# The first block of each head's attention scores: one fp32 matmul or three fp32r products

## The edit

The first block becomes three fp32r matmuls of 128 columns, from the split parts that the other blocks use. `k_first` and its copy on GpSimd are gone; a buffer `warm` of zeros takes its place in the matmuls that run ahead of the first data. `q_cos` of head s waits for `q_lo` of the head before it, which is the other reader of `rope_cos`, and no longer for scores.

```diff
-        k_first = sb("k_first", [P, BATCH, P])
+        warm = sb("warm", [P, P])
...
-                        if i == 0:
-                            nc.tensor.matmul(sc_bank[0][:, 0:P], rope_cos[:, 0:P], k_first[:, t, :],
-                                             start=True, stop=True)
-                            continue
-                        keys = slice(t * SEQ + (i - 1) * P, t * SEQ + (i + 1) * P)
-                        mm = three(sc_bank[p][:, (i % 2) * 2 * P:(i % 2 + 1) * 2 * P], (q_hi[:, tok(i)], q_lo[:, tok(i)]),
+                        w = P if i == 0 else 2 * P
+                        keys = slice(t * SEQ + (i + 1) * P - w, t * SEQ + (i + 1) * P)
+                        mm = three(sc_bank[p][:, (i % 2) * 2 * P:(i % 2) * 2 * P + w], (q_hi[:, tok(i)], q_lo[:, tok(i)]),
                                    (k_hi[:, keys], k_lo[:, keys]), True, True)
                     mm.then_inc(scores_done, 1)
...
-                nc.gpsimd.tensor_tensor(k_lo[:, cols(t)], k_rot[:, :], f32(k_hi[:, cols(t)]), ALU.subtract)
-                nc.gpsimd.tensor_copy(k_first[:, t, :], k_rot[:, 0:P]).then_inc(k_lo_ready, 1)
+                nc.gpsimd.tensor_tensor(k_lo[:, cols(t)], k_rot[:, :], f32(k_hi[:, cols(t)]), ALU.subtract)\
+                    .then_inc(k_lo_ready, 1)
...
             def q_cos(s):
                 dve.wait_ge(q_swapped, s + 1)
-                wait(dve, scores_done, 2 * s - 1)
+                wait(dve, q_lo_ready, s)
                 TT(rope_cos[:, :], pj_bank[TURN["q", s] % 2][:, :], cos_sb[:, :], ALU.mult).then_inc(proj_taken, 1)
```

More of the change, by code:

```diff
@@ L525, in _ @@
             for _ in range(12):
-                nc.tensor.matmul(sc_bank[0][:, 0:P], k_first[:, 0, :], k_first[:, 0, :], start=True, stop=True)
+                nc.tensor.matmul(sc_bank[0][:, 0:P], warm[:, :], warm[:, :], start=True, stop=True)
             pe.wait_ge(eye_in, 16)
@@ L738, in _ @@
         def _(pool):
-            nc.gpsimd.memset(k_first[:, 0, :], 0.0).then_inc(constant_set, 1)
+            nc.gpsimd.memset(warm[:, :], 0.0).then_inc(constant_set, 1)
             nc.gpsimd.memset(minus_half[:, :], -0.5).then_inc(constant_set, 1)
```

## What the kernel has to compute

```python
q = _rope(q, pos)
k = _rope(k, pos)
qg = q.reshape(B, S, N_KV_HEADS, G, HEAD_DIM)
scores = jnp.einsum('bqhgd,bshd->bhgqs', qg, k) * sm_scale
i = pos[:, None]
j = pos[None, :]
allowed = (j <= i) & (j > i - SLIDING_WINDOW)
scores = jnp.where(allowed[None, None, None], scores, neg)
attn = jax.nn.softmax(scores, axis=-1)
```

## Where the time went without the edit

| | before |
|---|---|
| time, median of 3 runs | 745.31 us (744.57 to 746.79) |
| profiled execution, its own time | 744.07 us |
| its span in the profile | 742.3 us |
| TensorE matmul busy (PE) | 712.6 us, 96% |
| TensorE weight load busy (PEld) | 608.0 us, 82% |
| VectorE busy (DVE) | 488.2 us, 66% |
| ScalarE busy (ACT) | 478.3 us, 64% |
| GpSimd busy (POOL) | 288.6 us, 39% |
| TensorE in the chain that ended last | 86% of the span |
| granted TensorE clock, mean | 0.984 of full |

### Profiler output for the unedited kernel

How to read it: one execution, slowest core, us unless ns; L and a number is a source line. 1 busy time by engine, 2 the same in 40 slices (tenths; PEclk the granted TensorE clock), 3 DMA queues, 4 the chain that set the end, 5 groups by cost and what they waited for, 6 DMA issues and landing times.

```text
span 742.3 us, 11449 instructions
## 1 busy us (share of the span) xinstructions
PE 712.6 (96%) x3872; PEld 608.0 (82%) x3872; DVE 488.2 (66%) x1222; ACT 478.3 (64%) x1185; POOL 288.6 (39%) x260
## 2 busy tenths in 40 slices
PE   7797999999999999999999999999999999989887
PEld 5686888888888888888888888888888888868665
DVE  6765666767576576777566676766765767688742
ACT  2686677767666677767666677776676677774200
POOL 6653425343332435343333435342424334344300
PEclk8998999999999999999999999999999999999989
DMA  7212011111011002110101111101011101000011
GB/s 252 57 30 71 15 30 51 36 42 30 15 30 44 15 30 57 29 44 29 30 15 42 28 45 33 52 18 30 28 30 29 30 15 57 30 1 1 0 44 71
DMA packets 15609, 28.47 MB, mean 38 GB/s; under 512 B 1856, under 2 KB 2112, under 8 KB 15552
## 3 DMA queue, kind: packets, MB, share of 16 engines
q1 hardware_dynamic: 15552, 27.75, 12.6%
HBM read 25.64 MB, written 2.10 MB: 37 GB/s over the span
## 4 chain that ended last, share of the span: by engine, by line
PE 86%; ACT 5%; DVE 4%; POOL 3%; issue 1%; DMA 1%; SPq 0%; ACTq 0%; DVEq 0%
PE pj L349 11%; PE pj L347 11%; PE pj L348 11%; PE ob L347 8%; PE ob L348 7%; PE ob L349 7%; PE pv L347 4%; PE pv L349 4%; PE pv L348 4%; PE tl L430 3%; PE sc L347 3%; PE sc L348 2%; PE sc L349 2%; PE tu L436 2%; POOL wo_lo L747 2%; PE sc L416 2%
## 5 line engine op out<-in xcount | busy, mean ns | idle before, releaser
L644 ACT ACTIVATE probs<-probs,row_min 128x256 f32<-128x256 f32 (+1 forms) x256 | 120.4, 472 | 89.1 <-DVE row_min L879 88.9
L775 POOL TENSOR_TENSOR probs<-probs,inv_sum 128x512 f32<-128x512 f32 x64 | 87.3, 1363 | 164.5 <-DVE inv_sum L886 164.5
L861 DVE TENSOR_TENSOR rope_cos<-pj,cos_sb 128x512 f32<-128x512 f32 x64 | 44.3, 692 | 132.7 <-PE sc L349 101.5
L584 ACT ACTIVATE rope_sin<-pj 64x512 f32<-64x512 f32 x128 | 75.9, 593 | 48.6 <-PE pj L349 47.6
L347 PE MATMUL ob<-wo_hi,oT_hi 128*128 128x512 f32 x256 | 102.5, 400 | 2.0 <-POOL wo_lo L747 2.0
L348 PE MATMUL ob<-wo_lo,oT_hi 128*128 128x512 f32 x256 | 101.1, 395 | 0.0
L347 PE MATMUL pj<-xT_hi,wq_hi 128*128 128x512 f32 x256 | 100.1, 391 | 0.5 <-POOL wq_lo L747 0.5
L349 PE MATMUL ob<-wo_hi,oT_lo 128*128 128x512 f32 x256 | 100.3, 392 | 0.0
L349 PE MATMUL pj<-xT_hi,wq_lo 128*128 128x512 f32 x256 | 100.0, 390 | 0.0
L348 PE MATMUL pj<-xT_lo,wq_hi 128*128 128x512 f32 x256 | 99.8, 390 | 0.0
L879 DVE CUSTOM_DVE_ANT_0 probs<-sc,band_sb 128x256 f32<-128x256 f32 (+1 forms) x256 | 84.1, 385 | 0.0
(11 more groups left out here) (189 smaller groups left out, 1777.5 us busy)
## 6 DMA issues: line engine op xcount, KB each, us to landing
raw<-in_wq SPq DMA_DIRECT2D x32, 256.0 KB, 2.6
raw<-in_wo SPq DMA_DIRECT2D x32, 256.0 KB, 2.7
resid<-in_x SPq DMA_DIRECT2D x8, 256.0 KB, 6.0
raw<-in_wk SPq DMA_DIRECT2D x8, 256.0 KB, 2.6
raw<-in_wv SPq DMA_DIRECT2D x8, 256.0 KB, 2.6
layer_out<-probs SPq DMA_DIRECT2D x8, 256.0 KB, 2.0
raw<-in_w_base SPq DMA_DIRECT2D x4, 256.0 KB, 3.5
ag_sb<-in_a_gate SPq DMA_DIRECT2D x1, 274.0 KB, 5.4
```

Of the source, the lines that this page charges most:

```text
L584: return nc.scalar.activation(dst, src, ACT.Copy)
L644: last = nc.scalar.activation(e, e, ACT.Exp, bias=row_min[:, s % SMALL, i:i + 1], scale=-1.0, accum_out=row_sum[:, s % SMALL, i:i + 1])
L775: nc.gpsimd.tensor_tensor(e, e, inv, ALU.mult).then_inc(probs_b_ready, 1)
L861: TT(rope_cos[:, :], pj_bank[TURN["q", s] % 2][:, :], cos_sb[:, :], ALU.mult).then_inc(proj_taken, 1)
```

## On the chip

Change in run time: +0.70%.

| | before | after |
|---|---|---|
| time, median | 745.35 us (744.57 to 747.18, 5 runs) | 750.48 us (749.66 to 752.55, 5 runs) |
| profiled execution, its own time | 744.07 us | 752.55 us |
| its span | 742.3 us | 750.8 us |
| PE busy | 712.6 us | 722.0 us |
| matmul instructions | 3872 | 3936 |

The ratio is 1.0070, with a 95% interval of 1.0046 to 1.0094: the change costs 5.1 us, between 3.4 and 7.0. The profiled execution of after is the slowest of its five, so the 8.5 us between the spans is not the price of the change; the places where the two traces part are added up at the very end.

The account below looks back on a forecast made before the run. The prediction took TensorE to bound the kernel where the change acts. Its terms summed to 745.3 + 7.5 (first block, 64 heads) - 0.4 (copy at the start) = 752.4 us, range 749.0 to 775.0.

Parts of the forecast that it names:

- TensorE bounds the kernel around the change, and ending VectorE's wait for scores brings nothing.: Steady heads: TensorE, busy 712.6 of 742.3 us, does not wait for VectorE, so ending its 101.5 us wait gains nothing.
- A 128-column product takes no less than the load of its weights, about 0.11 us.: First block: 128x128 fp32 weights need about 0.10 us, so no product comes much under 0.11 us, however few columns follow.
- The rival in which half the columns halve the product: First block: three products take 0.175 us, 0.058 less than now; 741.2 us; faster by over 0.3% was given 0.11.
- The rival in which it runs at the pace of the fp32 matmul: First block: 0.233 us per product, 0.467 us more per head; 774.8 us; no chance of its own, inside the range.
- The fp32 matmul takes 0.233 us and three products 0.35.: First block on TensorE: fp32 matmul 0.233 us now, three products 0.35 us after, 0.117 us more per head.
- Over 64 heads, +7.5 us.: First block of every head: the extra 0.117 us counted over 64 heads, +7.5 us.
- The copy that goes saves 0.4 us at the start.: Start: without the copy into k_first, q_lo, for which TensorE waited, begins 0.38 us earlier; -0.4 us.
- The sum of 752.4 us: Whole kernel: 745.3 + 7.5 - 0.4 = 752.4 us; slower by over 0.3% was given 0.83.

## Afterwards

### Why the direction and the mechanism were right, and two terms too large

The kernel became slower because the first block of each head now takes three weight loads of 0.11 us on TensorE where it took two, 0.33 us instead of 0.22, and TensorE hardly waits in the heads: it is busy for 712.6 of 742.3 us. With the three products alone in the kernel before, the time rose by 6.8 us (4.9 to 8.6); with everything else of the change and one fp32 matmul kept for the first block (of the high parts), the ratio was 1.0005 (0.9992 to 1.0018).

Point by point:

- *TensorE bounds the kernel around the change, and ending VectorE's wait for scores brings nothing.* Right. VectorE's wait of 101.5 us for scores did go away, and a wait for ScalarE's swap of the halves (`rope_sin`) took its place: 132.7 us idle ahead of the rotation before, 124.2 after. With the freed rotation, but without the three products, the heads from 6 on took 0.09 us more than before in all. One reading behind this step was off: TensorE's waits for `q_lo`, 5.8 us before, were both put at the start. One of 3.47 us is there; the other, of 2.28 us, comes at the last head. Before:

```profile
659.11 0.49 PE L416 MATMUL sc<-k_first,rope_cos 128*128 128x128 f32 x2 [2.28 <-DVE q_lo L871]
```

  After:

```profile
666.46 0.33 PE L347 MATMUL sc<-k_hi,q_hi 128*128 128x128 f32 x1 [2.20 <-DVE q_lo L868]
```

- *A 128-column product takes no less than the load of its weights, about 0.11 us.* Right, and shown both ways. With 64 moving columns in place of 128 the starts stayed 0.11 us apart and the time 750.74 us; with 64 weight columns in place of 128 they came 0.06 us apart and the time was 745.25 us. The rival in which half the columns halve the product (741.2 us) fails on the first of these. The rival in which it runs at the pace of the fp32 matmul, 0.233 us each (774.8 us), fails on the trace of the changed kernel, where the starts are 0.11 us apart. The Trainium skill, "TensorE: Matmul & The Clock Gate", section "LDWEIGHTS (loading the stationary operand)", says that a load takes its columns divided by 1.2 in ns, whatever the rows: 107 ns for 128 and 53 for 64. By that rule, the trace agrees, with 0.11 and 0.06 us.

- *The fp32 matmul takes 0.233 us and three products 0.35.* Close: 0.22 and 0.33 us by the loads. The 0.35 was read from 256-column products, at 0.117 us each; the 128-column ones are 0.11. The difference, which is what counts, was put at 0.117 us; the blocks differ by 0.11, and the ordinary heads by 0.10 to 0.13. The Trainium skill, "FP8 and Floating Point Precision", section "TensorE Precision Notes", says that true fp32 goes through the array four times; an estimate by that is 4 x 128 columns at 2.4 GHz, 0.213 us. The trace shows 0.22 us and two records, each with a weight load; whether the loads or the passes set these 0.22 us was not tried, and the price of the change is the same either way.

- *Over 64 heads, +7.5 us.* This term was too large, because it took every head as ordinary. In eight of the last 58 TensorE waits for another engine anyway (six for the split of an output weight, two for `q_lo`), and they grew by nothing; the other 50 bring the 58 to 5.75 us. The first heads are not ordinary either. Heads 2 and 3 grew by 0.12 and 0.11 us, but head 4, where TensorE waits over 3 us for ScalarE's probabilities (3.46 us before, 3.12 after), is 0.22 us shorter after, and 0.20 with the products alone; why it falls below its old length is open. Heads 2 to 5 together changed by -0.03 us in the trace of the changed kernel, and by +0.37 with the products alone.

- *The copy that goes saves 0.4 us at the start.* The direction was right, the size less: from the start of `k_lo` on GpSimd to the start of `q_lo` on VectorE it is 2.80 us before and 2.56 us after, 0.24 us less. The 0.38 us was the distance from the start of the copy to the start of GpSimd's next instruction; without the copy that instruction starts 1.65 us after `k_lo`, where the copy had started 1.51 us after it.

The sum of 752.4 us, +7.1, stands against a measured 750.48 us, +5.1 (3.4 to 7.0). The terms as the traces measure them make 5.75 - 0.03 - 0.24 = 5.5 us, with heads 0 and 1 left out, in which the clock hides the price in that trace; it lies inside this interval and inside that of the products alone. What is left, 0.4 us, is less than the runs can tell: six runs of the kernel with the products alone lie between 746.8 and 752.6 us. Much of that spread goes with TensorE's mean granted clock, which was 0.977 to 0.988 in the runs. Among executions at 0.982 the span was 743.1 us before (median of five), 748.7 after (one) and 749.2 with the products alone (median of three): 5.6 and 6.1 us more.

### What to carry to other kernels

On a kernel that TensorE bounds, count weight loads and not columns where products are narrow, as with 128 weight columns and 128 moving columns here: one fp32 matmul of 128 columns (two loads, 0.22 us) was cheaper than three fp32r products (three loads, 0.33 us), though per column a wide fp32r product costs about a quarter of it (0.117 us for 256 columns against 0.22 us for 128). A long wait on an engine that TensorE does not wait for can be taken away without any effect on the end; ask first what would end that wait next, which was here ScalarE's swap, and who is held up by it. And do not multiply a cost by the number of passes before looking which of them have a wait that swallows it.

### What the runs showed of the hardware

TensorE's clock at the start differs from execution to execution, by amounts as large as half of the change under study. In the trace before, the first two groups of four products of the first key projection are:

```profile
13.24 2.08 PE L368 MATMUL pj<-xT_hi,wk_hi 128*128 128x512 f32 x4 [0.69 <-ACT xT_hi L584]
15.11 1.91 PE L368 MATMUL pj<-xT_hi,wk_lo 128*128 128x512 f32 x4
```

In the trace of the kernel with the three products alone, the same two:

```profile
11.15 1.19 PE L368 MATMUL pj<-xT_hi,wk_hi 128*128 128x512 f32 x4 [0.72 <-ACT xT_hi L581]
12.18 1.08 PE L368 MATMUL pj<-xT_hi,wk_lo 128*128 128x512 f32 x4
```

There the granted clock from 10 to 20 us is 1.00 (2.4 GHz), against 0.66 before, where a part runs at 1.2 GHz; from the first start to the end of its last product, the projection takes 5.49 us before and 3.03 there. The slow stretch came later there: the clock is 0.50 from 23 to 26 us, over the second projection of the queries, which takes 4.60 us against 3.02 before. The first scores start at 26.30 us against 30.70; 2.09 us of this is an earlier start of the first projection, which is not the clock's doing. That execution took 746.8 us at a mean clock of 0.986, the others of the same kernel 750.9 to 752.6 at 0.980 to 0.982; only the one was profiled, so how much of the gap the start makes is not shown.

All six profiled executions have further stretches at 0.50, between 56 and 70 us and from 702 us on. One near 30 us, at the first scores, came only in those of after and of the kernel whose first block streams 64 key columns, and in none of the other four. After's TensorE waited 3.42 us for `q_lo`; the clock fell during that wait (0.79 from 28 to 29 us, 0.50 from 29 on), and from 30 us on the weight loads start 0.21 us apart instead of 0.11 to 0.12. The table by stretch (stretch, its length, PE busy, granted clock, DMA share, GB/s):

```profile
30.00:32.00 2.00, 2.00 (x10) 0.50 0.68 147
32.00:34.00 2.00, 2.00 (x12) 0.50 0.69 211
34.00:36.00 2.00, 2.00 (x13) 0.65 0.09 35
36.00:38.00 2.00, 2.00 (x13) 1.00 0.00 0
```

Before, after a wait of 3.47 us at the same place, the clock stayed at 1.00 from 30 to 40 us. Head 1 is 2.3 us longer in that trace of after than before, the largest part of what separates the 8.5 us between the two spans from the 5.75 us of the later heads. The others: head 0 begins its 256-column products 0.53 us earlier, heads 2 to 5 take 0.03 us less, and the part behind the last head's first 256-column product takes 0.99 us more. That last part is no price of the change either: with the products alone it takes 82.8 us, in the kernel before 82.9, after 83.9, and with 64 weight columns in the first block 84.3.
